# Row sorting in a graph network kernel: rows weighted after their last write, marks at the beginnings of layers

## What was changed

Before, a turn made two marks of the next turn after each comparator row from the second layer on, until all were made, and weighted all its rows behind the last layer. Now a share of the marks, 3 times the marks over 2 times the layers, rounded up (2 or 3), is made at the beginning of each layer from the second on. Rows that no later layer writes are weighted in the layer behind that of their last write, after its first comparator row; those of the last layer at the turn's end. PE adds the rows up in the order of their last write, where before it was the order of the first write to their place. The wait for the weights (`kept`) is now one for each row.

```diff
                     writes = [w for rows in self.plan for _, _, low, high in rows for w in low + high]
-                    order = sorted(self.outputs, key=lambda m: writes.index(home[m]))
+                    last_written = {w: n for n, rows in enumerate(self.plan) for _, _, low, high in rows for w in low + high}
+                    order = sorted(self.outputs, key=lambda m: (last_written[home[m]], writes.index(home[m])))
+                    self.final_in = [[m for m in order if last_written[home[m]] == n] for n in range(len(layers))]
+                    self.home_of = {m: home[m] for m in order}
                     self.homes = [home[m] for m in order]
                     self.orders = [m - self.outputs[0] for m in order]
@@
                         marks = list(range(turns[n + 1].slots)) if n + 1 < len(turns) else []
+
+                        def weigh(orders):
+                            for m in orders:
+                                dve.wait_ge(kept, orders_before[n] + m - t.outputs[0] + 1)
+                                row = t.cells[:, t.home_of[m], :]
+                                nc.vector.tensor_tensor(row, row, t.om[:, m - t.outputs[0], :], ALU.mult).then_inc(weighted, 1)
+
+                        share = -(-3 * len(marks) // (2 * len(t.plan)))
                         for layer, rows in enumerate(t.plan):
+                            for _ in range(share):
+                                if layer > 0 and marks:
+                                    mark(n + 1, marks.pop(0))
                             before = 0
-                            for one, other, low, high in rows:
+                            for at, (one, other, low, high) in enumerate(rows):
@@
                                 if high:
                                     step(nc.vector.tensor_tensor(t.rows(high), t.rows(one), t.rows(other), ALU.max))
-                                for _ in range(2):
-                                    if layer > 0 and marks:
-                                        mark(n + 1, marks.pop(0))
+                                if at == 0 and layer > 0:
+                                    weigh(t.final_in[layer - 1])
                             step.wait()
@@
                         for r in marks:
                             mark(n + 1, r)
-                        dve.wait_ge(kept, orders_before[n + 1])
-                        for m, w in zip(t.orders, t.homes):
-                            row = t.cells[:, w, :]
-                            nc.vector.tensor_tensor(row, row, t.om[:, m, :], ALU.mult).then_inc(weighted, 1)
+                        weigh(t.final_in[-1])
```

## The program it belongs to

```python
vals = jnp.where(nd[..., None], x[:, None, :, :], jnp.inf)
s = jnp.sort(vals, axis=2)
nv = nd.sum(2)
agg = jnp.zeros_like(x)
for tau, w in zip((0.25, 0.5, 0.75), (0.25, 0.5, 0.25)):
    pos = tau * jnp.maximum(nv - 1, 0)
    lo, hi = jnp.floor(pos), jnp.ceil(pos)
    frac = (pos - lo)[..., None]
    # v_lo, v_hi: the rows lo and hi of s
    agg = agg + w * (v_lo + frac * (v_hi - v_lo))
```

## Baseline

| | |
|---|---|
| time before, median of 3 runs | 1460.81 us (1460.3 to 1460.99) |
| profiled execution | 1463.81 us, span of its trace 1462.0 us |
| busy in the span | DVE 1170.6 us (80%), PE 940.2 us (64%), ACT 391.9 us (27%) |
| L976 and L978, DVE | 162.7 and 161.7 us busy; 34.4 us idle before L976 |
| L900, PE, the sums | 58.8 us busy; 67.1 us idle before it, until DVE L990 |
| L876, PE, the gather | 107.1 us busy in 2880 matmuls |

### One profiled run, no edit

The page is one execution under the profiler, slowest core; times in us unless marked ns, Lnnn a source line. Parts: engine busy times, 40 slices in busy tenths (PEclk is TensorE's granted clock), DMA queues, the critical chain, the costliest instruction groups (busy, mean ns, idle before and its releaser), DMA issues. The chain is left out here.

```text
span 1462.0 us, 30622 instructions
## 1 busy us (share of the span) xinstructions
PE 940.2 (64%) x12543; PEld 700.7 (48%) x12543; DVE 1170.6 (80%) x2008; ACT 391.9 (27%) x794; POOL 352.5 (24%) x412
## 2 busy tenths in 40 slices
PE   5565467757868731980378700447878886893998
PEld 3343244433455521830367600235555554893998
DVE  8999769989999988146678699767999999685443
ACT  1222232223222210142288730150000000552332
POOL 3334200000000000404266654171000000795011
PEclk8656578788757555585599855588999999896999
DMA  4100000000000000000000000000000000000001
GB/s 118 30 22 8 1 2 2 2 2 2 2 2 2 2 1 0 0 1 2 1 0 1 1 0 1 11 1 2 2 2 2 2 2 2 1 1 13 9 22 30
DMA packets 22808, 11.30 MB, mean 8 GB/s; under 512 B 11409, under 2 KB 22673, under 8 KB 22673
## 3 DMA queue, kind: packets, MB, share of 16 engines
q1 hardware_dynamic: 22672, 9.39, 2.6%
HBM read 7.28 MB, written 2.10 MB: 6 GB/s over the span
## 5 line engine op out<-in xcount | busy, mean ns | idle before, releaser
L976 DVE TENSOR_TENSOR room<-room 128x512 f32<-128x512 f32 (+4 forms) x213 | 162.7, 768 | 34.4 <-ACT room L923 18.5
L978 DVE TENSOR_TENSOR room<-room 128x512 f32<-128x512 f32 (+4 forms) x210 | 161.7, 771 | 0.7
L2073 PEld LDWEIGHTS x_gat<-PARTS,room 128*128 128x128 bf16 x3840 | 132.6, 99 | 19.6 <-issue 0.8
L2073 PE MATMUL x_gat<-PARTS,room 128*128 128x64 bf16 x3840 | 139.9, 194 | 0.0
L923 ACT COPY room<-se_gat 128x320 f32<-128x320 f32 (+5 forms) x124 | 58.0, 474 | 185.3 <-PE se_gat L876 161.0
L876 PE MATMUL se_gat<-room,PARTS 128*64 128x80 bf16 (+5 forms) x2880 | 107.1, 232 | 0.0
L1017 POOL COPY room<-room 128x256 f32 x16 | 6.4, 402 | 402.8 <-PEq L175 402.8
L900 PE MATMUL se_agg<-room,identf 128*128 128x512 f32 (+2 forms) x144 | 58.8, 570 | 67.1 <-DVE room L990 67.1
L2070 PE MATMUL x_gat<-room 128*128 128x512 bf16 x160 | 62.2, 389 | 54.5 <-DVE room L2118 34.1
L862 PE MATMUL se_gat<-room,onesb 128*128 128x320 bf16 (+5 forms) x124 | 48.2, 389 | 72.0 <-DVE room L956 68.9
L2109 DVE TENSOR_TENSOR room<-room,x_gat 128x1024 f32<-128x1024 f32 x72 | 87.4, 1214 | 0.7 <-PE x_gat L2073 0.7
(11 more groups left out here) (381 smaller groups left out, 2525.4 us busy)
## 6 DMA issues: line engine op xcount, KB each, us to landing
room<-in_adj_dram SPq DMA_DIRECT2D x16, 256.0 KB, 2.9
out_dram<-X SPq DMA_DIRECT2D x16, 128.0 KB, 2.0
room<-in_L_gnn_W_post_dram SPq DMA_DIRECT2D x2, 96.0 KB, 2.4
room<-in_L_gnn_b_dram SPq DMA_DIRECT2D x3, 64.0 KB, 3.2
room<-in_L_gnn_W_dram SPq DMA_DIRECT2D x2, 64.0 KB, 2.0
w<-in_L_gnn_W_dram SPq DMA_DIRECT2D x3, 32.0 KB, 3.3
room<-in_L_gnn_att_W_dram SPq DMA_DIRECT2D x1, 64.0 KB, 2.4
room<-in_L_gnn_W_pre_dram SPq DMA_DIRECT2D x4, 16.0 KB, 2.2
```

The costliest lines, as they stand in the source:

```text
L976: step(nc.vector.tensor_tensor(t.rows(low), t.rows(one), t.rows(other), ALU.min))
L978: step(nc.vector.tensor_tensor(t.rows(high), t.rows(one), t.rows(other), ALU.max))
L2073: mm = nc.tensor.matmul(piece[:, g, :], marks[:, g * N:(g + 1) * N], PARTS[:, part, s * SG + g, :], start=False, stop=True, skip_group_che ...
```

## A guess before measuring

The prediction took selection as bound by DVE inside a turn, and by PE's gather at several turn boundaries. Costs of +20 us less 3, 2 and 3 us given back made net +12 us: 1473 us, range 1463 to 1484 us.

## On the chip

The edit cost 0.93% of the run time.

The change makes the kernel slower by 0.9%: 1474.05 us (median of 4, 1472.09 to 1475.37) against 1460.55 us (1459.01 to 1460.99), a ratio of 1.0093 with a 95% interval of 1.0076 to 1.0111. The forecast was 1473 us. Some executions of a kernel are slow ones, over 1.5% above its fastest; every ratio here leaves them out.

The account below looks back on a forecast made before the run.

Parts of the forecast that it names:

- The gather of the second turn of 11 slots: Start of that turn: the eleventh mark moves from 370.7 to 382.4 us, so the gather ends at about 407 us; +10 us.
- The other late gathers: Late marks elsewhere: +2.4 us from the turn of 10 slots, +4 us at that of 20; turn of 10 begins 1 us later.
- The order of the sums: Behind late gathers: sums no longer follow what the next turn overwrites first; +3 us, an estimate.
- Three terms: Given back in selection: last sums -3 us, the wait before the turn of 14 slots -2 us, gaps at layers' beginnings -3 us.
- The last sums: Very end of selection: sums trail the weights by about 3.5 us; -3 us.
- The gaps at the beginnings of layers: Gaps of 0.1 to 0.2 us at layers' beginnings, about 25 of them filled; -3 us.
- The wait of 1.7 us ahead of the turn of 14 slots: Before the turn of 14 slots: a wait for sums is given back; -2 us.

## Afterwards

### Why the prediction was right in its time, and where its sum was wrong

**The main cause.** The time rose by 13.5 us (1460.55 to 1474.05 us) because the marks of the next turn are now made later. PE can't begin a gather before its chunk of marks is complete, so the gathers end later, and DVE stands still at the turns' starts. Its waits in selection rose from 27.0 to 50.6 us, and selection ended 21.6 us later. The return stage, right behind selection, which returns the sums to the nodes and isn't touched by the change, ran at the full granted clock in the profiled execution and gave 14.4 us of that back. With the marks moved alone, selection ended 13.9 us later and the kernel took 1473.98 us; with the weights and the order of the sums moved alone, selection ended 5.6 us later. So the marks are most of the cost and the moved weights, with their new order of the sums, a smaller part.

**The gather of the second turn of 11 slots: right, and shown.** The prediction put its eleventh mark at the seventh layer, 11.7 us later, and asked for 10 us of delay. The profile has that mark 31.6 us after its turn's start, where before it was 19.7 us. DVE waited 12.3 us at the next turn's start, not at all before: 9.0 us for the gather and 3.2 us for the sums behind it. Two kernels settle it, both with the whole change and 190 added matmuls on an idle PE in the last turn. In the one with that single turn's marks put back the wait was gone, and selection ended 10.9 us earlier than in the other.

**The other late gathers: right in kind, somewhat small.** Forecast were 2.4 us more at the first turn of 11 slots, 4 us at the turn of 20, and a start of the turn of 10 that comes 1 us later. The waits there grew by 3.6, 5.0 and 1.9 us, and the turn of 10 began 3.6 us later. Only the one at the turn of 20 is the marks' alone (6.88 us with the marks left as before and the rest of the change made, 11.98 us with only the marks moved). At the turn of 10 and the first of 11 the waits were 4.82 and 3.59 us with the marks left, and 4.90 and 4.37 us with only the marks moved, against 3.62 and 1.78 us before: both parts of the change lengthen them.

**The order of the sums: its 3 us came behind the late gathers, and about as much again came where no gather was late.** The prediction gave the new order 3 us behind late gathers. From the last copy of a gather to the turn's start DVE waited 2.4 us at the turn of 10, 2.4 us at the first turn of 11 and 3.2 us at the second. In the old order it was 1.8, 1.5 and 1.5 us (before; the last with only the marks moved). That is 3.2 us together. Left out of the forecast were 1.49 us each at the second and third turns, where DVE hadn't waited; with the marks left alone they were 1.48 and 1.49 us. The first words that a turn overwrites are no longer the first that are summed. The old order beside the moved weights, where a sum that comes first can be of a row weighted last, was no better: that kernel took 1482.63 us.

**What was to be given back inside selection: wrong.** Three terms stood for 8 us.
- The last sums were to end 3 us nearer to the last weight. They still trail by 3.6 us (3.5 before). In the turn of 20 slots nine of the twelve rows are written last in the network's last two layers, so most weights could hardly move (L973 are the weights, L990 a comparator's minimum):

```profile
599.53 2.09 DVE L973 TENSOR_TENSOR room<-room 128x256 f32<-128x256 f32 x6
601.54 0.41 DVE L990 TENSOR_TENSOR room<-room 128x256 f32<-128x256 f32 x1
601.99 1.10 DVE L973 TENSOR_TENSOR room<-room 128x256 f32<-128x256 f32 x3
```

- The gaps at the beginnings of layers were to be filled, 3 us. They weren't: each layer ends with `step.wait()`, a wait for its own last comparator, and the marks now stand behind it. The gap moved ahead of the mark, as in the row below (L959 the marks, L992 a comparator's maximum). The turn of 11 slots took 46.7 us without its starting wait both before and after.

```profile
370.40 0.77 DVE L959 TENSOR_SCALAR room<-POS 128x1024 bf16<-128x1024 bf16 x2 [0.16 <-DVE room L992]
```

- The wait of 1.7 us ahead of the turn of 14 slots did go. So some 2 us of the 8 came.

**What made the time fit: not foreseen.** The prediction had selection 12 us longer and nothing behind it. Selection was 21.6 us longer, and the same 160 matmuls of the return stage took 23.9 us at a granted clock of 1.00 in place of 38.3 us at 0.53. Two errors of opposite sign, some 10 us in selection and 14 us behind it, leave a forecast 1 us from the measured 1474 us. That it came so near is luck: the mechanism in selection was right, its sum was too small, and a stage that the prediction left at nothing made up for it. By these profiles the change costs about 23 us where the return stage runs at the same clock in both kernels, an estimate (1470.4 less 1462.0, plus 14.4). It rests on one profiled execution of each kernel, whose spans are 8.4 us apart where the medians are 13.5; what the stage took in the others isn't known.

**What stays open.** What decides the clock of the return stage. A late end of selection isn't enough: with 15.4 us of pure delay in the kernel before the stage took 37.2 us in the one trace. Keeping PE busy at the beginning of the last turn with 190 matmuls didn't decide it either: the stage took 37.2 us in the kernel before and 23.9 us in the changed one. In the three traces with 23.9 us (the change with and without these matmuls, and the weights moved alone) the weights and the sums that follow them are spread over the last layers. But it also took 38.9 us in one such kernel, that with one turn's marks put back, so that isn't enough. The traces show one thing more. In all nine the clock was at half in the last turn's sorting or fell to it there, and rose to full during the last sums. Where the stage took 23.9 us, the rise came 2.6 to 2.7 us ahead of the stage's first copy, and the clock stayed full to its end. In the other six it came 3.5 to 5.1 us ahead, once 2.1 us, and the clock fell again 1.3 to 3.4 us into the stage. Before, then after (stretch, its length, busy us of PE, PEld, DVE, ACT and POOL, granted clock, DMA share, GB/s; the first copy is at 586.11 and at 607.68 us):

```profile
576.00:581.00 5.00, 2.98 (x7) 2.47 (x8) 4.86 (x15) 0.00 (x0) 0.00 (x0) 0.50 0.00 0
581.50:588.00 6.50, 4.53 (x24) 3.51 (x23) 0.06 (x1) 0.75 (x2) 1.90 (x5) 1.00 0.00 0
588.50:624.42 35.92, 33.92 (x152) 31.13 (x151) 6.74 (x16) 5.25 (x14) 13.11 (x27) 0.50 0.00 0
```

```profile
600.00:604.50 4.50, 4.49 (x11) 3.60 (x12) 3.06 (x9) 0.00 (x0) 0.00 (x0) 0.50 0.01 2
605.50:607.50 2.00, 1.13 (x6) 0.64 (x4) 0.00 (x0) 0.37 (x1) 0.00 (x0) 1.00 0.00 0
```

So in these nine traces the stage's length goes with the moment of the rise, against the pause of PE between the sums and the stage. No run sets that moment by itself, and why the clock then falls or stays isn't shown. The kernel with only the weights moved showed both groups of times by itself (1448.6 to 1456.2 and 1470.2 to 1471.4 us), with the stage's length known only in the one of 1456.2 us, and the kernel before had one time of 1445.8 us beside 1456.7 to 1461.8 us. The Trainium skill, "TensorE: Matmul & The Clock Gate", section "What's actually happening", says that the unit that gates the clock watches how busy PE has been, in windows that run freely and don't start with the kernel. The two groups of times of one kernel, and the different moments of the rise, fit that; no run here shows the mechanism.

### What to carry to other kernels

- Work made for another engine's next stage (here the marks) has a deadline: count back from the consumer's length, here 24.6 us of gather for a chunk of 11 slots. A chunk that needs all its pieces is only as early as its last one, and spreading the pieces for smoothness delays that one.
- Filler work hides a dependency gap only if it is issued ahead of the wait. And the first thing to ask of "do it as soon as it is final" is how much becomes final early.
- Compare stage ends, not only times. A stage behind the change ran at another granted clock and, in the two profiles, hid two thirds of what the change had lost.

### What the runs showed of the hardware

- The return stage, the same instructions every time, came in two lengths over nine traces: 23.9 us (three times) at a granted clock of 1.00, and 37.1 to 38.9 us (six times) at half for nearly all of it. The 128x64 f32 matmuls took 276 ns on average in the one and 418 ns in the other.
- A DVE instruction that waits for the one just before it starts about 0.18 us later than an independent one: 1.32 us against 1.14 us behind a 128x1024 f32 maximum. The Trainium skill, "VectorE: DVE Perf Modes", section "The DRAIN you can't avoid", has copies with a semaphore after each take as long as copies with one after the last. No run here compares that. What costs time here is the next instruction's wait, as the rows show: the first three with the wait ahead of the last of them, the last two without.

```profile
211.71 1.22 DVE L976 TENSOR_TENSOR room<-room 128x1024 f32<-128x1024 f32 x1
212.84 1.22 DVE L978 TENSOR_TENSOR room<-room 128x1024 f32<-128x1024 f32 x1
214.16 1.23 DVE L976 TENSOR_TENSOR room<-room 128x1024 f32<-128x1024 f32 x1
...
227.65 1.22 DVE L978 TENSOR_TENSOR room<-room 128x1024 f32<-128x1024 f32 x1
228.79 1.22 DVE L976 TENSOR_TENSOR room<-room 128x1024 f32<-128x1024 f32 x1
```
